# The first expert phase's operands made in the last turn of linear attention

## The chip, the cores and the metric

The kernel runs on one core of a Trainium2 chip. The metric is the device time of one execution in microseconds; the median of the runs of one kernel is compared with that of the other. The core's engines run their own instruction streams side by side and meet at semaphores: TensorE (PE) multiplies and transposes, VectorE (DVE) and ScalarE (ACT) do elementwise work, SyncE (SP) issues the transfers. Every engine takes its instructions in the order in which they were written for it, so a wait holds up all that is queued behind it.

## The reference

Three layers with residuals over 64 sequences of 32 tokens, 512 features (2048 tokens, 16 tiles of 128):

```
x = x + xattn(layernorm(x), ctx_1024)
x = x + attn(layernorm(x))        # below
x = x + ffn(x)                    # 16 blocks, top 4 of a router
# inside attn:
x2 = x + pointwise(conv(x)); q, k, v = x2 @ w_qkv; rope; phi = elu + 1
attn = causal linear attention(phi(q), phi(k), v) @ w_o
x2 = x2 + sigmoid(delta(x2) @ w_gate + b) * attn
h = (x2 - mean) / sqrt(var + 1e-5) * ln_g + ln_b
gw = softmax(h @ w_moe_gate)      # 4 experts, all computed
return x2 + sum_e gw_e * (silu(h @ w1_e + b1) @ w2_e + b2)
```

All arithmetic is float32. A product is made of three fast ones, of a rounded high part ("hi") and the rest ("lo") of each operand: hi*hi, lo*hi, hi*lo (lines 83 to 85).

## The kernel before

`build` calls three stages in turn, each a block whose end all engines wait for: `cross_attention`, `linear_attention` and `feed_forwards`.

`linear_attention` goes over the tokens in 8 chunks of 256 (two tiles), in a loop of turns i = -1 to 7 (CHUNKS is 8). A turn holds the second half of chunk i (scores, heads, reciprocals and their spreading, the output product with w_o, the mix with the gate, x2) and the first half of chunk i+1 (query, key, gate, value), so PE has dense work of chunk i+1 to fill the waits of chunk i. The last turn (i = 7) has only the second half. On PE it is: scores (L741), 8 heads (L758, L762), `spread_reciprocals` (L770), `output` (48 matmuls, L83 to L85), `x2_transposed` (L801). Between them stand DVE and ACT steps: `mask` (L1040), `reciprocals` (L1047, L1049), `delta` (L1056), `normalised` (L1062), ACT's copy to `side_hi` (L916), DVE's `side_lo` (L962), `mix` (L1071, L1073), ACT's copy to `xn` (L942) and `x2_rows` (L1080 to L1087: statistics and residual). SP writes x2 to a scratch in DRAM (`x2_out`, L660), and as soon as the last scores are done it fetches the first up weights of two pairs and the first down weights (L667, L668) into `passing`, whose old content (`heads`) is dead then.

`feed_forwards` takes 20 steps per half of the tokens: a phase is 16 steps of the expert layer (or 4 of the last layer) over 1024 tokens. A step has two up products q0 and q1, each of seven block products after Strassen and Winograd: operands A11, S1, A12, S2, S4, S3, A22 (from the tokens, of 2 x 512 columns each, in `r_hi` and `r_lo`) with weights and sums of weights (`up_hi`, `up_lo`). A block product is 6 matmuls of 512 columns. ACT copies partial results out of PSUM (`copy_first` L1564, `copy_fifth` L1570, `copy_second` L1576), because the next product accumulates on the same bank; DVE adds (`add_first` L1803 and so on); ACT applies SiLU twice (`hidden`, L1583 and L1584); DVE makes the low part (L1824); then the down products run. PE's order in a step is A11, S1, A12, S2, S4, S3 of q0, then A11, S1, A12, S2 of q1, A22 of q0, S4, S3 of q1, down products, A22 of q1, down products. S2 of q1 waits for ACT's `copy_first(q1)`, which stands behind the three `hidden` calls of q0 on ACT.

Ahead of step 0 the first phase's tokens are prepared in this stage: SP loads `ln_g`, `ln_b`, `w_moe` (L1276) and tiles 0 to 7 of x2 (L1277 into `stage`, L1278 into `h_raw`), DVE normalises them (L1716), PE transposes them (`lead_turn`, L1340, eight PSUM banks), ACT scales them into `h_raw` (L1523), PE makes the expert logits (`lead_logits`, L1348: four matmuls a tile with 4 columns against 128 x 128 stationary), DVE forms four sums (L1772 to L1784), ACT and DVE split seven operands (L1536, L1767), and in the same queues the weights of pairs 0 and 1 are summed and split (L1496, L1501; L1669 to L1684) and so are the first down weights (L1648, L1689). The second down weights can be fetched only when the first are split, since both use one raw buffer (`down_weights`, L1298). Tiles 8 to 15 and the later phases are prepared one tile a step (`leads`).

Of the kernel before, what the change touches and what calls it, by code (L numbers as in the profile page):

```python
# [25 lines left out]
P = 128  # L26
# [60 lines left out]

def staged(keep, n):

    return keep["passing"][:, n % 2 * DC * D:(n % 2 + 1) * DC * D].rearrange("p (k n) -> p k n", n=D)  # L90
# [9 lines left out]
def cross_attention(nc, dram, keep):  # L100
    with ExitStack() as stack:
# [39 lines left out]
        eps = fr.sbuf("eps", [P, 1])  # L141
# [415 lines left out]
def linear_attention(nc, dram, keep):  # L557
    with ExitStack() as stack:
# [14 lines left out]
        xc = [fr.sbuf(f"xc{i}", [P, DC, CHUNK]) for i in range(3)]  # L573
        main_hi = fr.sbuf("main_hi", [P, DC, CHUNK], F32R)
        main_lo = fr.sbuf("main_lo", [P, DC, CHUNK], F32R)
        part = fr.sbuf("part", [P, DC, CHUNK])
# [3 lines left out]
        q = fr.sbuf("q", [P, DC, CHUNK])  # L580
        k = fr.sbuf("k", [P, DC, CHUNK])

        exq = fr.sbuf("exq", [P, DC, CHUNK])
        swap = fr.sbuf("swap", [P, DC, CHUNK])
# [16 lines left out]
        eps = fr.sbuf("eps", [P, 1])  # L601
        x2_mv = fr.sbuf("x2_mv", [P, CT, 2])
        x2_stats = fr.sbuf("x2_stats", [P, CT, 6])

        den = scores[0][:, 0:CT, :].rearrange("p t n -> p (t n)")
# [11 lines left out]
        names = ("small_in moe_w_in stage_hi stage_lo eps_set std_done rstd_done heads_zero "  # L617
                 "half_done xn_done xnT_ps xT_done conv_step y_hi_done y_lo_done pw_ps xc_done xc_hi_done xc_lo_done "
# [7 lines left out]
        SMALL = 7  # L626
# [17 lines left out]
        def _(sp):  # L644

            for n in range(1, WO):
# [4 lines left out]
                else:  # L651
                    for t, name in ((w_dw, "w_dw"), (cos, "cos"), (sin, "sin"), (half_b_gate, "b_gate"), (causal, "causal"),
                                    (ones_strip, "ones_strip"), (spread, "spread")):
# [25 lines left out]
        def _(pe):  # L679
# [123 lines left out]

            transpose_norm(0)
            pointwise(0)
            for i in range(-1, CHUNKS):
# [25 lines left out]
                if after:  # L832
                    gates(i + 1)
                if i >= 0:
# [7 lines left out]
        def _(act):  # L842
# [44 lines left out]
            act.wait_ge(s["eps_set"], 1)  # L887
# [8 lines left out]
            act.wait_ge(s["half_done"], 1)  # L896

            for i in range(-1, CHUNKS):
                n, first, after = i + 1, i < 0, i + 1 < CHUNKS
                if after:  # L900
                    xc_high(n)
                    if first:
                        norm_copy(1)
                        own_tap(1)
                        weight_hi(WG)
                if not first:
# [15 lines left out]
                if not first and i + 2 < CHUNKS:  # L922
                    norm_copy(i + 2)
                    own_tap(i + 2)
                if not first:
# [3 lines left out]
                    a.then_inc(s["gate_done"], 1)  # L929
                if after:  # L930
# [1110 lines left out]
```

## Time and profile before

| what | us |
| --- | --- |
| median of 3 runs | 2454.55 (2451.99 to 2454.66) |
| the profiled execution's own time | 2451.62 |
| its span | 2449.8 |
| PE busy | 2349.5 (96% of the span) |
| DVE, ACT busy | 1633.8 (67%), 1133.4 (46%) |
| linear attention ends, feed forwards begins | 714.6 |
| first up product begins on PE | 740.27 |
| S2 of q1 of step 0 begins on PE | about 769.0 |

Times on the axis are from the start of the span. The profile has each engine's busy time, its waits with the instruction that released them, the TensorE clock granted in each stretch (1.00 is 2.4 GHz, 0.50 is 1.2 GHz), and a timeline of instructions. "Busy" on PE is not PE at its peak: a matmul at the lower clock is as busy as one at the higher.

### The profile page before, as it was taken

How to read it: one execution, taken by the hardware profiler on the slowest of the kernel's cores; microseconds unless marked ns; L12 is line 12 of the kernel's file. 1: busy time of each engine (PE TensorE's matmuls, PEld its weight loads, DVE VectorE, ACT ScalarE, POOL GpSimd, SP SyncE). 2: the span in 40 equal slices, each digit the busy share in tenths (PEclk: the TensorE clock that was granted, in tenths of full speed). 3: DMA queues.
4: the chain of work that ended last, by engine and by line, in shares of the span. 5: the costliest groups of instructions: out<-in, count | busy, mean ns of one | idle time of the engine just before them, and what ended most of it. 6: DMA issues, size and time to landing. Idle time of an engine off the chain costs nothing.

```text
span 2449.8 us, 34857 instructions
## 1 busy us (share of the span) xinstructions
PE 2349.5 (96%) x13326; PEld 1935.3 (79%) x13344; DVE 1633.8 (67%) x2654; ACT 1133.4 (46%) x1715; POOL 3.7 (0%) x5
## 2 busy tenths in 40 slices
PE   5999969999968999999999999999999999999999
PEld 3776668989956888888888888888888888777777
DVE  6766567877757566657566696576576666857763
ACT  3333253553445544545453555353444445544452
POOL 0000000000000000000000000000000000000000
PEclk9999989999978999999999999999999999999999
DMA  9776420000021111111111111111111111111211
GB/s 369 289 279 257 155 76 10 10 18 10 10 93 52 56 65 57 56 57 58 47 52 57 58 45 57 52 48 61 43 65 44 53 55 61 48 35 58 80 35 43
DMA packets 49249, 188.38 MB, mean 77 GB/s; under 512 B 7248, under 2 KB 7504, under 8 KB 45008
## 3 DMA queue, kind: packets, MB, share of 16 engines
q1 hardware_dynamic: 49104, 186.36, 21.7%
q8 instruction: 101, 1.65, 0.3%
q14 instruction: 44, 0.36, 0.1%
HBM read 177.95 MB, written 8.39 MB: 76 GB/s over the span
## 4 chain that ended last, share of the span: by engine, by line
PE 66%; DVE 3%; issue 1%; ACT 0%; DMA 0%; SPq 0%; DVEq 0%; ACTq 0%
PE ff_ps_down L83 11%; PE ff_ps_down L85 11%; PE ff_ps_down L84 11%; PE ff_ps_up L83 10%; PE ff_ps_up L85 10%; PE ff_ps_up L84 10%; PE ff_ps_lead L1348 1%; DVE ff_stats L1695 0%; PE ff_ps_lead L1340 0%; PE ff_ps_up L1368 0%; PE ff_ps_up L1348 0%; DVE r_lo L1767 0%; DMA ff_stage<-x_scratch 0%; DVE x_res L1838 0%; DVE ff_down_lo L1689 0%
## 5 line engine op out<-in xcount | busy, mean ns | idle before, releaser
L83 PE MATMUL ff_ps_up<-r_hi,ff_up_hi 128*128 128x512 f32 x1120 | 450.2, 402 | 12.8 <-ACT ff_stage L1564 11.9
L85 PE MATMUL ff_ps_up<-r_hi,ff_up_lo 128*128 128x512 f32 x1120 | 438.4, 391 | 0.0
L84 PE MATMUL ff_ps_up<-r_lo,ff_up_hi 128*128 128x512 f32 x1120 | 437.9, 391 | 0.0
L83 PE MATMUL ff_ps_down<-ff_down_hi,ff_hid_hi 128*128 128x512 f32 x864 | 339.9, 393 | 0.0
L85 PE MATMUL ff_ps_down<-ff_down_hi,ff_hid_lo 128*128 128x512 f32 x864 | 336.6, 390 | 0.0
L84 PE MATMUL ff_ps_down<-ff_down_lo,ff_hid_hi 128*128 128x512 f32 x864 | 336.2, 389 | 0.0
L1843 DVE SCALAR_TENSOR_TENSOR x_res<-ff_ps_down,ff_share,x_res 128x512 f32<-128x512 f32 x256 | 191.6, 749 | 187.2 <-PE ff_ps_down L85 184.9
L1824 DVE TENSOR_TENSOR ff_hid_lo<-ff_stage,ff_hid_hi 128x512 fp32r<-128x512 f32 x320 | 220.5, 689 | 139.5 <-ACT ff_stage L1584 137.3
L83 PEld LDWEIGHTS ff_ps_up<-r_hi,ff_up_hi 128*128 128x128 f32 x1120 | 212.0, 189 | 57.9 <-issue 11.2
L85 PEld LDWEIGHTS ff_ps_up<-r_hi,ff_up_lo 128*128 128x128 f32 x1120 | 211.3, 189 | 45.1
L84 PEld LDWEIGHTS ff_ps_up<-r_lo,ff_up_hi 128*128 128x128 f32 x1120 | 211.7, 189 | 42.5
L1564 ACT ACTIVATE ff_stage<-ff_ps_up 128x512 f32<-128x512 f32 x80 | 46.9, 586 | 413.3 <-PE ff_ps_up L85 413.3
L1583 ACT ACTIVATE ff_hid_hi<-ff_stage,ff_up_bias 128x512 fp32r<-128x512 f32 x240 | 173.5, 723 | 116.4 <-DVE ff_stage L1803 60.6
L85 PEld LDWEIGHTS ff_ps_down<-ff_down_hi,ff_hid_lo 128*128 128x128 f32 x864 | 162.2, 188 | 34.5
L84 PEld LDWEIGHTS ff_ps_down<-ff_down_lo,ff_hid_hi 128*128 128x128 f32 x864 | 162.3, 188 | 33.5
L83 PEld LDWEIGHTS ff_ps_down<-ff_down_hi,ff_hid_hi 128*128 128x128 f32 x864 | 162.4, 188 | 32.8
L1584 ACT ACTIVATE ff_stage<-ff_stage,ff_up_bias 128x512 f32<-128x512 f32 x240 | 170.2, 709 | 0.0
L83 PE MATMUL ff_ps_down<-r_hi,ff_hid_hi 128*128 128x512 f32 x416 | 163.7, 394 | 0.0
L85 PE MATMUL ff_ps_down<-r_hi,ff_hid_lo 128*128 128x512 f32 x416 | 162.1, 390 | 0.0
L84 PE MATMUL ff_ps_down<-r_lo,ff_hid_hi 128*128 128x512 f32 x416 | 161.9, 389 | 0.0
L1501 ACT ACTIVATE ff_up_hi<-ff_sums 128x1024 fp32r<-128x1024 f32 x80 | 84.3, 1053 | 138.9 <-DVE ff_sums L1674 138.9
L1803 DVE TENSOR_TENSOR ff_stage<-ff_ps_up,ff_stage 128x512 f32<-128x512 f32 x80 | 54.9, 686 | 106.6 <-PE ff_ps_up L85 91.5
(271 smaller groups left out, 4208.2 us busy)
## 6 DMA issues: line engine op xcount, KB each, us to landing
passing<-up_w SPq DMA_DIRECT2D x80, 512.0 KB, 3.4
passing<-down_w SPq DMA_DIRECT2D x80, 512.0 KB, 3.4
xa_ctxT<-ctxT SPq DMA_DIRECT2D x16, 2056.0 KB, 8.2
passing<-ctxN SPq DMA_DIRECT2D x8, 2048.0 KB, 13.3
xa_ctxN<-ctxN SPq DMA_DIRECT2D x8, 2048.0 KB, 13.3
passing<-attn_w SPq DMA_DIRECT2D x5, 1024.0 KB, 5.6
x_res<-x SPq DMA_DIRECT2D x4, 1024.0 KB, 11.5
xa_ctxR<-ctxR SPq DMA_DIRECT2D x64, 64.0 KB, 11.3
```

What stands on the lines that cost most here:

```text
L83: pe.matmul(out, w_hi, m_hi, start=first, stop=False, skip_group_check=resumed)
L84: pe.matmul(out, w_hi, m_lo, start=False, stop=False, skip_group_check=resumed)
L85: return pe.matmul(out, w_lo, m_hi, start=False, stop=last, skip_group_check=resumed)
L1348: mm = pe.matmul(lead_bank(i)[:, 0:logits], h_raw[:, DC * g + c, t * P:(t + 1) * P], w[:, c, :], start=c == 0, stop=c == DC - 1)
L1501: act.activation(up_hi[q % 2][:, 3:7], weight_sums, copy).then_inc(s["up_sum_hi"], 1)
L1564: act.activation(stage[0], chain_bank(q)[:], copy).then_inc(s["copied"], 1)
L1583: act.activation(hid_hi[:, g, f, :], src, func, bias=bias)
L1584: act.activation(stage[at], src, func, bias=bias).then_inc(s["hid_hi_done"], 1)
L1803: dve.tensor_tensor(stage[0], ps_2[:], stage[0], ALU.add).then_inc(s["added"], 1)
L1824: dve.tensor_tensor(hid_lo[:, g, f, :], stage[at], hid_hi[:, g, f, :].bitcast(F32), ALU.subtract).then_inc(s["hid_done"], 1)
L1843: a = dve.scalar_tensor_tensor(row, ps_down[t % 3][:], share[:, tile, e:e + 1], row, ALU.mult, ALU.add)
```

## The change

- Tokens: `h_raw` becomes `lead`, a buffer that lives over both stages. In linear attention its quarters serve as `xc[0]`, `q`, `swap` and `k`, which are dead when the first tokens are written there. Another buffer, `lead_x2`, takes the tokens read back; in the earlier turns it is `xc[2]` and `part`.
- SP reads x2 of tiles 0 to 3 back (`lead_in(0)`, 1 MB) at the end of turn 5, and of tiles 4 to 7 (`lead_in(1)`, 1 MB, the same buffer) in the last turn, once the first four are transposed; this read stands ahead of the weight fetches.
- Deviations of tiles 0 to 7 are made in turn 6 (ACT's square root, DVE's reciprocal, `lead_norm(0)`), those of tiles 8 to 15 at the end of step 0 of feed forwards.
- The last turn's PE queue gets `lead_transposed` and `lead_logits` between its own steps, ACT's gets copies and high parts, DVE's gets norm, sums and low parts.
- In feed forwards the whole preparation of tokens is gone. The split of pair 1's sums of weights, the first down weights and the end of the softmax move into step 0, where the first down weights are split only after `copy_second(q0)`.
- `ln_g`, `ln_b`, `w_moe` are loaded with linear attention's small tables (10 instead of 7), `eps` is set once.

```diff
             def x2_out(i):
...
-            for i in range(CHUNKS - 1):
+            for i in range(CHUNKS - 2):
                 x2_out(i)
-
+            sp.wait_ge(s["x2_out"], 16 * (CHUNKS - 2))
+            sp.wait_ge(s["mix_step"], 2 * (CHUNKS - 2))
+            sp.wait_ge(s["y_lo_done"], CHUNKS)
+            lead_in(0)
+            x2_out(CHUNKS - 2)
+
+            sp.wait_ge(s["xnT_ps"], CHUNKS + DC)
+            lead_in(1)
             sp.wait_ge(s["scores_ps"], CT * CHUNKS)
...
+            def lead_transposed(g, c):
+                n = DC * g + c
+                pe.wait_ge(s["xn_done"], CHUNKS + g + 1)
+                if n < 2:
+                    pe.wait_ge(s["gate_x_done"], CHUNKS)
+                else:
+                    pe.wait_ge(s["xT_done"], CHUNKS + n - 1)
+                for t in range(TILES_PER_GROUP):
+                    mm = pe.transpose(ps_b[:, n % 2, t * P:(t + 1) * P], lead_x2[:, t, c * P:(c + 1) * P], ident[:])
+                mm.then_inc(s["xnT_ps"], 1)
+
+            def lead_logits():
+                pe.wait_ge(s["xT_done"], CHUNKS + 2 * DC)
...
+                for u in range(HALF_TILES):
+                    g, t = divmod(u, TILES_PER_GROUP)
+                    for c in range(DC):
+                        mm = pe.matmul(ps_c[:, 0, EXPERTS * u:EXPERTS * (u + 1)], lead[:, DC * g + c, t * P:(t + 1) * P],
+                                       w_moe[:, c, :], start=c == 0, stop=c == DC - 1)
+                mm.then_inc(s["logit_ps"], 1)
...
                             query_part(i + 1, 2 * part_of + 1)
+                        else:
+                            lead_transposed(0, 2 * part_of)
+                            lead_transposed(0, 2 * part_of + 1)
                         for n in range(4 * part_of, 4 * part_of + 4):
                             head(i, n)
                 if after:
                     key_part(i + 1, 0)
                     key_part(i + 1, 1)
+                else:
+                    lead_transposed(1, 0)
+                    lead_transposed(1, 1)
                 if i >= 0:
                     spread_reciprocals(i)
...
+                else:
+                    lead_transposed(1, 2)
+                    lead_transposed(1, 3)
...
                     output(i)
                 if after:
                     gates(i + 1)
+                else:
+                    lead_logits()
                 if i >= 0:
                     x2_transposed(i)
...
@@ scalar, linear attention, in the turn
+                if not after:
...
+                    for c in range(DC):
+                        lead_copy(0, c)
+                    act.wait_ge(s["xT_done"], CHUNKS + DC)
+                    lead_high(0, A11, lead[:, 0:2, :])
+                    lead_high(1, A12, lead[:, 2:4, :])
                 if not first:
                     act.wait_ge(s["heads_ps"], STEPS * (i + 1))
                     act.activation(exq[:], wide(ps_d), copy).then_inc(s["num_done"], 1)
...
+                if not after:
+                    lead_copy(1, 0)
+                    lead_copy(1, 1)
...
+                elif i + 2 == CHUNKS:
...
+                    act.activation(rstd[:, 0:HALF_TILES], mean_var[:, 0:HALF_TILES, 1], ACT.Sqrt, bias=eps[:]).then_inc(s["std_done"], 1)
+                elif not after:
+                    lead_copy(1, 2)
+                    lead_copy(1, 3)
+                    act.wait_ge(s["xT_done"], CHUNKS + 2 * DC)
+                    lead_high(2, A22, lead[:, 6:8, :])
+                    act.wait_ge(s["lead_sum"], 1)
+                    lead_high(3, S1, lead_sums[0])
...
+                if not after:
+                    act.wait_ge(s["lead_sum"], 2)
+                    lead_high(4, S2, lead_sums[1])
+                    act.wait_ge(s["lead_sum"], 3)
+                    lead_high(5, S4, lead_sums[0])
+                    act.wait_ge(s["lead_sum"], 4)
+                    lead_high(6, S3, lead[:, 4:6, :])
@@ vector, linear attention, in the turn
+                    if not after:
+                        lead_low(0, A11, lead[:, 0:2, :])
                     reciprocals(i)
                     delta(i)
+                    if not after:
+                        lead_norm(1)
+                        lead_low(1, A12, lead[:, 2:4, :])
                     normalised(i)
...
+                if not after:
...
+                    lead_total(lead_sums[0], lead[:, 4:6, :], lead[:, 6:8, :], ALU.add)
...
+                    lead_total(lead_sums[1], lead_sums[0], lead[:, 0:2, :], ALU.subtract)
+                    lead_low(2, A22, lead[:, 6:8, :])
+                    lead_low(3, S1, lead_sums[0])
...
+                    lead_total(lead_sums[0], lead[:, 2:4, :], lead_sums[1], ALU.subtract)
+                    lead_low(4, S2, lead_sums[1])
                 if not first:
                     mix(i)
+                if not after:
+                    dve.wait_ge(s["logit_ps"], 1)
+                    lead_total(lead[:, 4:6, :], lead[:, 0:2, :], lead[:, 4:6, :], ALU.subtract)
+                    dve.tensor_copy(share[:, 0:HALF_TILES, :], ps_c[:, 0, 0:HALF_TILES * EXPERTS].rearrange("p (t e) -> p t e", e=EXPERTS))
+                    lead_low(5, S4, lead_sums[0])
+                    lead_low(6, S3, lead[:, 4:6, :])
...
+                elif after:
+                    dve.wait_ge(s["std_done"], 2)
+                    dve.reciprocal(rstd[:, 0:HALF_TILES], rstd[:, 0:HALF_TILES]).then_inc(s["rstd_done"], 1)
...
+                    lead_norm(0)
                 if not first:
                     x2_rows(i)
@@ feed forwards, scalar
                 copy_first(q0)
                 copy_fifth(q0)
-                down_weight_hi(q1)
-                copy_second(q0)
+                if not n:
+                    up_sum_hi(1)
+                    copy_second(q0)
+                    down_weight_hi(0)
+                    down_weight_hi(q1)
+                    act.wait_ge(s["small_in"], 16 * SMALL)
+                else:
+                    down_weight_hi(q1)
+                    copy_second(q0)
                 hidden11(q0)
...
@@ feed forwards, vector, ahead of the steps
             up_sums(0)
-            for i in range(TILES_PER_GROUP):
-                norm(i)
             up_plain_lo(0)
+            softmax_begin(0)
             up_sum_lo(0)
...
             up_sums(1)
             up_plain_lo(1)
```

On DVE step 0 gets `up_sum_lo(1)` ahead of `add_second(q0)`, then `down_weight_lo(0)` and `softmax_end(0)` behind it; at the end of step 0 ACT and DVE make the deviations of tiles 8 to 15.

## Rows read from the trace of the kernel before

**Rows 1.** The page, busy time of each engine (us, share, instructions).
```profile
PE 2349.5 (96%) x13326; PEld 1935.3 (79%) x13344; DVE 1633.8 (67%) x2654; ACT 1133.4 (46%) x1715; POOL 3.7 (0%) x5
```
**Rows 2.** Waits, 640 to 790 us (in total, times, longest).
```profile
PE ff_ps_down L1340 <- DVE ff_stage L1716: 11.9, 1, 11.9
PE ff_ps_up L83 <- ACT ff_stage L1564: 10.4, 1, 10.4
```
**Rows 3.** Waits of PE, 770 to 2449 us.
```profile
PE ff_ps_up L83 <- ACT ff_stage L1564: 1.5, 3, 0.6
```
**Rows 4.** Windows of 2 us: PE, PEld, DVE, ACT, POOL busy, then PEclk, DMA, GB/s.
```profile
698.00:700.00 2.00, 2.00 (x9) 2.00 (x10) 0.00 (x0) 0.27 (x1) 0.00 (x0) 0.50 0.00 0
...
704.00:706.00 2.00, 2.00 (x18) 2.00 (x18) 0.00 (x0) 0.00 (x0) 0.00 (x0) 0.97 0.00 0
...
726.00:728.00 2.00, 1.98 (x9) 1.98 (x10) 1.34 (x3) 2.00 (x7) 0.00 (x0) 0.50 0.65 172
728.00:730.00 2.00, 2.00 (x20) 2.00 (x19) 0.00 (x0) 1.97 (x5) 0.00 (x0) 0.99 0.22 90
...
732.00:734.00 2.00, 2.00 (x11) 2.00 (x11) 0.16 (x1) 2.00 (x7) 0.00 (x0) 0.50 0.01 4
```
**Rows 5.** Timeline of PE in the last turn (start, us, what, idle before).
```profile
690.83 3.49 PE L770 MATMUL la_ps_a<-la_scores,la_spread 128*128 128x256 f32 x8 [2.33 <-DVE la_scores L1049]
697.98 0.58 PE L83 MATMUL la_ps_d<-la_side_hi,la_late_hi 128*128 128x256 f32 x1 [3.66 <-DVE la_side_lo L962]
...
709.24 1.09 PE L801 MATMUL la_ps_a<-identity,la_gate 128*128 128x128 f32 x8 [2.57 <-DVE la_gate L1073]
```
**Rows 6.** Timeline of DVE, last turn and first work of feed forwards.
```profile
682.93 4.87 DVE L1040 TENSOR_TENSOR la_scores<-la_ps_c,la_causal 128x512 f32<-128x512 f32 x8 [2.50 <-PE la_ps_c L741]
...
714.16 0.17 DVE L1087 COPY x_mean_var<-la_x_mv 128x4 f32<-128x4 f32 x1
...
721.60 1.91 DVE L1716 TENSOR_SCALAR ff_stage<-ff_stage,x_mean_var,ff_rstd 128x512 f32<-128x512 f32 x4 [3.66 <-DMA ff_stage<-x_scratch]
...
753.11 1.22 DVE L1689 TENSOR_TENSOR ff_down_lo<-passing,ff_down_hi 128x1024 fp32r<-128x1024 f32 x1
```
**Rows 7.** The transfer of L1277 (tile ff_stage), from issue to landing.
```profile
DMA to landing us min/median/max: 5.5/5.5/5.5
```
**Rows 8.** Timeline of PE at the start of feed forwards.
```profile
722.20 2.82 PE L1340 MATMUL ff_ps_down<-identity,ff_stage 128*128 128x128 f32 x12 [11.86 <-DVE ff_stage L1716]
...
728.78 2.74 PE L1348 MATMUL ff_ps_down<-ff_w_moe,ff_h_raw 128*128 128x4 f32 x24
...
733.05 6.97 PE L1348 MATMUL ff_ps_up<-ff_w_moe,ff_h_raw 128*128 128x4 f32 x32
740.27 0.79 PE L83 MATMUL ff_ps_up<-r_hi,ff_up_hi 128*128 128x512 f32 x1 [0.26 <-DVE ff_share L1721]
...
748.58 0.40 PE L85 MATMUL ff_ps_up<-r_hi,ff_up_lo 128*128 128x512 f32 x1
759.35 0.76 PE L83 MATMUL ff_ps_up<-r_hi,ff_up_hi 128*128 128x512 f32 x1 [10.38 <-ACT ff_stage L1564]
...
768.74 0.40 PE L85 MATMUL ff_ps_up<-r_hi,ff_up_lo 128*128 128x512 f32 x1
```
**Rows 9.** Timeline of ACT in step 0.
```profile
759.58 1.06 ACT L1508 ACTIVATE ff_down_hi<-passing 128x1024 fp32r<-128x1024 f32 x1
...
762.90 1.28 ACT L1583 ACT_TABLE_LOAD   x1
764.20 0.72 ACT L1583 ACTIVATE ff_hid_hi<-ff_stage,ff_up_bias 128x512 fp32r<-128x512 f32 x1
...
768.14 0.58 ACT L1564 ACTIVATE ff_stage<-ff_ps_up 128x512 f32<-128x512 f32 x1
```
**Rows 10.** The page, a transfer of down weights (KB each, us to landing).
```profile
passing<-down_w SPq DMA_DIRECT2D x80, 512.0 KB, 3.4
```
**Rows 11.** Timeline at the start of linear attention.
```profile
311.08 0.17 DVE L1096 TENSOR_SCALAR la_half_b_gate<-la_half_b_gate 128x4 f32<-128x4 f32 x1 [0.21 <-DMA la_spread<-spread]
```

More of the change, by code:

```diff
@@ L85, in three_products, with op_rows @@
     return pe.matmul(out, w_lo, m_hi, start=False, stop=last, skip_group_check=resumed)
+A11, S1, A12, S2, S4, S3, A22 = range(7)
+def op_rows(o):
+    return slice(2 * o, 2 * o + 2)
 def staged(keep, n):
@@ L885, in negative_exp, with lead_copy, lead_high @@
                 act.activation(buf[:], buf[:], ACT.Exp, scale=-1.0).then_inc(steps, 1)
-            act.wait_ge(s["eps_set"], 1)
+            def lead_copy(g, c):
+                n = DC * g + c
+                act.wait_ge(s["xnT_ps"], CHUNKS + n + 1)
+                act.activation(lead[:, n, :], ps_b[:, n % 2, :], ACT.Identity, bias=keep["ln_b"][:, c:c + 1],
+                               scale=keep["ln_g"][:, c:c + 1]).then_inc(s["xT_done"], 1)
+            def lead_high(count, o, src):
+                act.wait_ge(s["gate_ps"], CHUNKS)
+                act.activation(keep["r_hi"][:, op_rows(o), :], src, copy).then_inc(s["lead_hi"], 1)
             act.activation(rstd[:], mean_var[:, :, 1], ACT.Sqrt, bias=eps[:]).then_inc(s["std_done"], 1)
@@ L1084, in x2_rows, with lead_norm, lead_low, lead_total @@
                     dve.bn_aggr(x2_mv[:, t, :], x2_stats[:, t, :]).then_inc(s["x2_stats"], 1)
-                dve.wait_ge(s["x2_stats"], 2 * CT * (i + 1))
+                dve.wait_ge(s["x2_stats"], X2_STEPS * i + 2 * CT)
                 dve.wait_ge(s["x_done"], i + 1)
-                dve.tensor_copy(keep["mean_var"][:, tiles, :], x2_mv[:])
-            dve.memset(eps[:], EPS).then_inc(s["eps_set"], 1)
+                dve.tensor_copy(keep["mean_var"][:, tiles, :], x2_mv[:]).then_inc(s["x2_stats"], 1)
+            def lead_norm(g):
+                dve.wait_ge(s["lead_in"], 16 * (g + 1))
+                for t in range(TILES_PER_GROUP):
+                    u = TILES_PER_GROUP * g + t
+                    a = dve.tensor_scalar(lead_x2[:, t, :], lead_x2[:, t, :], mean_var[:, u, 0:1], rstd[:, u:u + 1], ALU.subtract, ALU.mult)
+                a.then_inc(s["xn_done"], 1)
+            def lead_low(count, o, src):
+                dve.wait_ge(s["lead_hi"], count + 1)
+                dve.tensor_tensor(keep["r_lo"][:, op_rows(o), :], src, keep["r_hi"][:, op_rows(o), :].bitcast(F32), ALU.subtract).then_inc(s["lead_lo"], 1)
+            def lead_total(out, a, b, op):
+                dve.tensor_tensor(out, a, b, op).then_inc(s["lead_sum"], 1)
             dve.wait_ge(s["std_done"], 1)
@@ L1156, in feed_forwards @@
         x, ident, mean_var = keep["x"], keep["ident"], keep["mean_var"]
-        A11, S1, A12, S2, S4, S3, A22 = range(7)
         B11, B21, B22, T1, T2, T3, T4 = range(7)
@@ L1235, in feed_forwards, with led, ops @@
         bias_steps = [n for n in range(steps) if bias_at(n)]
[L1237 to L1243 removed]
+        def led(i):
+            return i + 1 - HALF_TILES
+        def ops(p, o):
+            return 7 * (p - 1) + o + 1
         def chain_bank(q):
@@ L1370, in operand @@
             def operand(n, i, o):
-                if opens[n] and not i:
-                    pe.wait_ge(s["op_lo"], 7 * plan[n][0] + o + 1)
+                if n and opens[n] and not i:
+                    pe.wait_ge(s["op_lo"], ops(plan[n][0], o))
             def step(n):
@@ L1629, in step @@
                     deviations(slice(HALF_TILES * (p - 1), HALF_TILES * p), HALF_TILES * p)
+                if not n:
+                    deviations(slice(HALF_TILES, TILES), 0)
+                    act.activation(shut[:], shut_in[:].rearrange("p g b -> p (g b)"), copy).then_inc(s["shut_done"], 1)
                 if n in soft_at:
@@ L1854, in step @@
                 add_first(q0)
-                down_weight_lo(q1)
-                add_second(q0)
+                if not n:
+                    up_sum_lo(1)
+                    add_second(q0)
+                    down_weight_lo(0)
+                    softmax_end(0)
+                    down_weight_lo(q1)
+                else:
+                    down_weight_lo(q1)
+                    add_second(q0)
                 hidden_lo(q0, 0, 0, 0)
```

215 lines of the change are left out of this document (101 added, 114 removed).

## The prediction

> **What bounds the kernel now.** The page comes first: PE is busy 2349.5 of 2449.8 us, DVE and ACT far less [rows 1]. A change that adds or removes no PE work in the steps can win only what PE stands idle or works at the lower clock. The waits of PE say where that is: from 770 us to the end it waited 1.5 us for a copy of ACT, in three pieces, and hardly for anything else [rows 3]. Between 640 and 790 us it waited 11.9 us for the first normalised tokens and 10.4 us for the first copy of step 0 [rows 2]. So the place to read is the border between the two stages, in the timeline by engine and in windows of 2 us, whose clock column shows 0.50 over most of it [rows 4]. Two marks carry the argument: the first up product starts at 740.27, and the last matmul of A12 of q1 of step 0 at 768.74 [rows 8], so S2 of q1 starts at 768.97. From there PE runs without a break. Whatever the change does is the shift of that second mark, and some small terms.
>
> **The last turn, which gets longer.** The last turn is no dense stage: it is a chain of DVE, ACT and PE steps in which PE idles 2.33, 3.66 and 2.57 us [rows 5]. The idle time is usable only where the added work doesn't stand on the chain. I follow PE's queue as it is written.
>
> 1. Transposes of tiles 0 to 3. Turn 6 has them ready: their read is issued after turn 5, takes 5.5 us [rows 7], and DVE's norm (1.91 us) goes into its 2.50 us of idle time ahead of the masks [rows 6]. 16 transposes at 1.09/8 us each [rows 5] are 2.2 us on PE. The masks pace the heads (4.87/8 = 0.61 us each [rows 6]), and hide about half. Last head: 690.83 - 2.33 = 688.5 before [rows 5], 689.5 after: +1.0.
> 2. Tiles 4 to 7. Their read can't be issued until tiles 0 to 3 are transposed, at about 687.7, since both use one buffer. It takes 5.5 us [rows 7]: 693.2. DVE by then has one low part, the reciprocals and the delta behind it (about 694.1), and needs 1.91 us for the norm [rows 6]: 696.0. PE has had nothing since 689.5; `lead_transposed(1, 0)` stands ahead of the spreading in its queue. Eight transposes at the lower clock, 2.82/12 = 0.235 us each [rows 8], 1.9 us; then the spreading, 3.49 us [rows 5]: it ends at 701.5 instead of 690.83 + 3.49 = 694.3. That is +7.2, and it is the wait that the change adds. Behind it are queued the spreading, the output and x2 on PE, and through them DVE and ACT.
> 3. From the end of the spreading to the output product it was 697.98 - 694.3 = 3.7 us (DVE, ACT, DVE). The second eight transposes go under it at no price; were it not there they would cost 1.9. Output starts at 705.2.
> 4. Output. It took 709.24 - 2.57 - 697.98 = 8.7 us [rows 5], because the clock was 0.50 until about 704 and 0.97 after [rows 4]. Now PE has worked from 696.0 to 703.3 ahead of it, so it may start at the higher clock. Bounds: 5.8 us (48 at 0.12, the pace of its last third) and 8.7. I take 6.3: the end is at 711.5 instead of 706.7, +4.8.
> 5. Logits, ahead of `x2_transposed`. Before, 64 records took from 728.78 to 740.0, 11.2 us: 0.114 us each for 24 at the higher clock, 6.97/32 = 0.218 us for the last 32 [rows 8], as the clock fell to 0.50 while PE worked at nothing else [rows 4]. Bounds: 7.3 us (all at 0.114) and 14 (all at 0.218). I take 10.4, a start at the higher clock like before. The mix (two DVE operations of 1.22) that used to stand here hides under it. Logits end at 721.9.
> 6. x2: eight transposes at the lower clock, 1.9 us, instead of 1.09: PE ends at 723.8 instead of 710.3. ACT must first make the last high part (1.06 [rows 9]), DVE the last sum and two low parts (1.22 each [rows 6]), ahead of the copy and `x2_rows`; that adds about 0.8. The stage ends at 728.7 instead of 714.3 [rows 6]: **+14.3**.
>
> **Feed forwards, which starts sooner after the border.** Of 25.6 us between the border (714.65) and the first product (740.27 [rows 8]) there remain DVE's four sums of weights (1.5 us, which stood there), plain low part (0.95), softmax begin (0.4) and low part of sums (1.2): 4.0 us. First product: 733.0 instead of 740.27. A11, S1 and A12 need no more waits, S2 and what follows neither, as `copy_first` and `copy_fifth` stand first on ACT. PE does 30 block matmuls at 0.43 us (lower clock, [rows 8]: 18 from 740.27 to 748.98 less one pause) and then 0.23: S4 of q0 ends some 10.0 us after the first product.
>
> Then a chain begins that used to lie under the preparation. The first down weights are split only behind `copy_second(q0)`, low part behind `add_second`: 0.7 + 1.22 us [rows 6]. SP may fetch the second ones only then: 3.4 us [rows 10]. ACT waits for them with its whole queue behind: 1.06 us for their high part, 1.28 for the SiLU table, 764.20 to 768.72 = 4.5 us for three `hidden` and `copy_first(q1)` [rows 9], 0.2 to PE. Sum 12.3: S2 of q1 starts 22.3 us after the first product, PE having stood some 7 us after A12 of q1. Before it was 768.97 - 740.27 = 28.7. So it starts at 755.3: **-13.7** against 768.97.
>
> **Small terms.** PE comes out of that stall at 0.50 where it had 1.00. Before, one such stretch lasted 2.9 us (759.35 to about 762.2) and one 6 (697.98 to 704); half is lost: bounds 1.4 and 3, I take +2.3. The square root for tiles 8 to 15 makes ACT load the SiLU table again in step 1; three waits of at most 0.6 us [rows 3] are the nearest rows: +0.5 (0 to 1.3). Three more small loads ahead of the tables' semaphore, for which DVE waited until 311.08 [rows 11]: 0 to 1.4 us, +0.4. The table loads of turn 6 (two of 1.28) and the later x2 rows of that turn lie in idle time of ACT and of DVE. The weight fetches in the last turn come some 4 us later and are wanted 30 us after: nothing.
>
> **Sum.** -13.7 + 2.3 + 0.5 + 0.4 = -10.5. The profiled execution had 2451.6 us, so 2441.1; the median of the runs lies 2.9 higher, so 2444 by it. I say 2443.
>
> Two rules of the Trainium skill are weighed. The clock rose from 0.50 to 0.99 at 728 [rows 4], when PE had done nothing but transposes since 722.20 [rows 8]. "TensorE: Matmul & The Clock Gate", Part 4: PE-mode transpose, says that a transpose doesn't count as work for the clock; by that rule the output product would start at the lower clock after the transposes, take 8.7 us instead of 6.3, and the time would be 2445. The row speaks against it here. And the first SiLU began 0.02 us after its table load of 1.28 [rows 9]. "ScalarE: Activation LUTs", What ACT_TABLE_LOAD costs, puts a switch at about 2.66 us with a drain; by it the chain of step 0 would be 1.4 longer. The row shows no such drain behind this load.
>
> **The rivals.**
> - *Milder last turn* (0.22). The second read lands earlier, or PE keeps the higher clock through spreading and logits: 3 us less for the logits, 1.7 for the spreading, about 1 elsewhere. Gain 13 to 18, some 2437. For it: PE works more densely there. Against: 6.5 us without work from 689.5 to 696.
> - *The stall only moves* (0.27). The change does what it says, but the tokens weren't what PE waited for: the last turn at the lower clock in output and logits (+2.4, +3.6) and a chain in step 0 that is 1 or 2 us longer eat most. Gain 0 to 7, some 2448. For it: the 10.4 us of [rows 2] were a wait for ACT's queue, which still holds all weights. The skill's two rules point this way.
> - *Slower* (0.08). The second read lands so late that the last turn pays more than the border gives. The border gives 25.6 - 4.0 = 21.6 and 28.7 - 22.3 = 6.4, less 3.2 of small terms: 24.8 us; the turn costs 14.3. From 10.5 us more on it is slower. The read would have to land 16 us after its issue instead of 5.5, behind a write of x2 or among the weight fetches, or with 6 us of lower clock 10 us. At 15 us more than forecast: 2459. Against it: it is issued ahead of these fetches.
> - The forecast, gain 7 to 13: 0.43.
>
> **How the numbers follow.** About 0.2%, 4.9 us, is what a measurement of this kernel can tell from no change. Faster by more: 0.43 + 0.22 + 0.10 of the second rival = 0.75. Within: the other 0.17. Slower: 0.08. The range reaches from the gain of 20 to about none: 2434 to 2453.
>
> **What would show it.** In the profile after: PE idle before its second group of transposes, 6 to 7 us, released by DVE's norm, and that by the transfer; the spreading behind it; logits between output and x2 with the clock falling in them; the border at about 728.7; first product 4 us behind it; one stall of PE in step 0 of some 7 us, released by ACT's `copy_first` (L1564's successor), with ACT idle for a transfer of down weights. Wrong would be a border before 722 or after 733, no stall in step 0, or any new wait of PE in the turns before the last.

## The result and the profile after

| | us |
|---|---|
| before, median of 5 runs beside the changed kernel | 2454.66 (2451.99 to 2456.31) |
| after, median of 5 runs | 2445.16 (2442.76 to 2447.23) |
| ratio, with its 95% interval | 0.9962 (0.9951 to 0.9973) |
| profiled execution after: its time, its span | 2442.76, 2441.0 |

The kernel is 0.38% faster, 9.5 us, with 95% bounds of 6.6 and 12.0 us. The forecast was 2443 us, 11.6 below the 2454.6 of the kernel before, from terms that add up to 10.5. The page of the kernel after, busy time of each engine, to be read beside [rows 1]:

```profile
PE 2347.3 (96%) x13326; PEld 1932.6 (79%) x13344; DVE 1633.0 (67%) x2646; ACT 1130.3 (46%) x1694; POOL 3.7 (0%) x5
```

PE does the same 13326 instructions in 2.2 us less. Its idle time fell from 100.3 us to 93.7 (span less busy). So the time came out of PE's idle time and its clock, as the forecast held. The waits of the kernel after between 640 and 790 us, with the total, the times and the longest, answer to [rows 2]:

```profile
PE ff_ps_up L83 <- DVE ff_up_lo L1814: 9.0, 1, 9.0
...
PE ff_ps_up L83 <- ACT ff_stage L1699: 6.8, 1, 6.8
PE la_ps_b L844 <- DVE la_lead_x L1201: 6.6, 1, 6.6
...
ACT ff_down_hi L1643 <- DMA passing<-down_w: 5.1, 1, 5.1
```

The same view of PE alone, from 770 us to the end, answers to [rows 3]:

```profile
PE ff_ps_up L83 <- ACT ff_stage L1699: 1.5, 3, 0.6
```

Before there were 11.9 us for the tokens and 10.4 for the first copy. Now there are 9.0 at the border, 6.8 in step 0, and 6.6 inside the last turn, which is new. The steps behind are as they were: 1.5 us in three pieces. The timeline of PE shows where the three waits lie (start, length, what, idle before), together with the other marks of the stretch:

```profile
685.18 1.95 PE L772 MATMUL la_ps_c<-passing,lead 128*32 128x128 f32 x64
...
699.52 1.97 PE L844 MATMUL la_ps_b<-identity,la_lead_x 128*128 128x128 f32 x8 [6.57 <-DVE la_lead_x L1201]
701.28 3.23 PE L801 MATMUL la_ps_a<-la_scores,la_spread 128*128 128x256 f32 x8
704.35 1.04 PE L844 MATMUL la_ps_b<-identity,la_lead_x 128*128 128x128 f32 x8
708.18 0.58 PE L83 MATMUL la_ps_d<-la_side_hi,la_late_hi 128*128 128x256 f32 x1 [2.79 <-DVE la_side_lo L1069]
...
737.07 0.79 PE L83 MATMUL ff_ps_up<-r_hi,ff_up_hi 128*128 128x512 f32 x1 [8.96 <-DVE ff_up_lo L1814]
758.46 0.79 PE L83 MATMUL ff_ps_up<-r_hi,ff_up_hi 128*128 128x512 f32 x1 [6.79 <-ACT ff_stage L1699]
```

Linear attention does not begin at the same place in the two traces: its first table load starts at 305.13 before and at 307.94 after, and between 305.1 and 309.5 in the nine traces of this study, although the work ahead of it was left alone. Absolute times would mix this drift of 2.8 us in. So I measure from the start of the last scores, 681.78 before and 685.18 after. The forecast's marks are put on the same axis by taking 681.78 off them.

| mark, us behind the last scores | before | forecast | after |
|---|---|---|---|
| last head of the mask chain ends | 6.7 | 7.7 | 7.8 |
| second transposes start | none | 14.2 | 14.3 |
| output product starts | 16.2 | 23.4 | 23.0 |
| output product ends | 24.9 | 29.7 | 31.5 |
| logits end | none here | 40.1 | 41.0 |
| linear attention ends on DVE | 32.5 | 46.9 | 47.6 |
| first up product starts | 58.5 | 51.2 | 51.9 |
| S2 of q1 of step 0 starts | 87.2 | 73.5 | 73.3 |

The spans are bridged in full: the border gives 13.9 (87.2 - 73.3); the way from the first table load to the scores is 0.6 longer (377.24 for 376.65); the rest behind S2 is 1.7 longer (1682.5 for 1680.8); the later start of linear attention is 2.8. -13.9 + 0.6 + 1.7 + 2.8 = -8.8, and 2449.8 - 2441.0 is 8.8. Of the 0.6, 0.5 lies ahead of the scores of the stage's second chunk (108.60 and 109.14 behind the first table load). From these to the last scores it takes 268.05 before and 268.10 after, so the turns before the last got no new wait, as forecast. Ahead of that point the traces scatter: the seven with the changed kernel's code there have 109.1 to 111.1. Without the drift the change is worth 11.6 in these two traces, and 9.5 by the medians; single traces can differ by this much.

### The profile page after: what moved, and what is told of

Its sections match the earlier page's. It is cut to its first block, busy times and chain, and to the rows that moved or that the text cites. A ratio compares the mean times of both kernels' runs of the same rounds, so it can differ in the third digit from the quotient of the medians.

```text
span 2441.0 us, 34825 instructions
## 1 busy us (share of the span) xinstructions
PE 2347.3 (96%) x13326; PEld 1932.6 (79%) x13344; DVE 1633.0 (67%) x2646; ACT 1130.3 (46%) x1694; POOL 3.7 (0%) x5
## 4 chain that ended last, share of the span: by engine, by line
PE 66%; DVE 3%; issue 1%; ACT 1%; DMA 0%; ACTq 0%; DVEq 0%
PE ff_ps_down L83 12%; PE ff_ps_down L85 11%; PE ff_ps_down L84 11%; PE ff_ps_up L83 10%; PE ff_ps_up L85 10%; PE ff_ps_up L84 10%; PE ff_ps_lead L1488 1%; DVE ff_stats L1825 0%; PE ff_ps_lead L1480 0%; PE ff_ps_up L1508 0%; ACT ff_stage L1719 0%; DVE x_res L1974 0%; DVE ff_down_lo L1819 0%; DVE x_res L1972 0%; DVE ff_up_lo L1814 0%
## 5 line engine op out<-in xcount | busy, mean ns | idle before, releaser
L1979 DVE SCALAR_TENSOR_TENSOR x_res<-ff_ps_down,moe_share,x_res 128x512 f32<-128x512 f32 x256 | 191.8, 749 | 187.1 <-PE ff_ps_down L85 184.7
L1699 ACT ACTIVATE ff_stage<-ff_ps_up 128x512 f32<-128x512 f32 x80 | 46.9, 586 | 414.9 <-PE ff_ps_up L85 414.8
## 6 DMA issues: line engine op xcount, KB each, us to landing
xa_ctxR<-ctxR SPq DMA_DIRECT2D x64, 64.0 KB, 11.3
```

Source lines behind the costliest of these rows:

```text
L1699: act.activation(stage[0], chain_bank(q)[:], copy).then_inc(s["copied"], 1)
L1979: a = dve.scalar_tensor_tensor(row, ps_down[t % 3][:], share[:, tile, e:e + 1], row, ALU.mult, ALU.add)
```

## The experiments

All but the last are edits of the changed kernel. Gains in text are by ratios, each to runs of the kernel before on the same chip, times 2454.6 us; an interval of a ratio is some 3 to 4 us to either side, so a gain of 4 us over the change stands on the marks of the traces and not on the times alone.

### What ends the new wait of 6.6 us

Theory A: DVE's queue ends it. The norm of the second tokens stands behind the reciprocals and the delta. Its rival: the transfer ends it, since one buffer holds both halves and the second read must wait for the first transposes. The trace of after alone has the two less than 1.2 us apart: the read is issued at 691.10 and lands 5.4 us later, at 696.5; the delta ends at 697.6. SP's queue, the transfer's time to landing, and DVE's timeline of the kernel after:

```profile
691.10 0.36 SPq L684 DMA_DIRECT2D la_lead_x<-x_scratch  x1
...
DMA to landing us min/median/max: 5.4/5.4/5.4
...
693.23 1.23 DVE L1207 TENSOR_TENSOR r_lo<-lead,r_hi 128x1024 fp32r<-128x1024 f32 x1 [1.88 <-ACT r_hi L963]
694.38 0.42 DVE L1154 TENSOR_SCALAR la_scores<-la_ps_a 128x256 f32<-128x256 f32 x1
694.83 1.75 DVE L1156 RECIPROCAL la_scores<-la_scores 128x256 f32<-128x256 f32 x1
696.50 1.13 DVE L1163 TENSOR_TENSOR la_gate<-la_gate_x 128x992 f32<-128x992 f32 x1
697.58 0.51 DVE L1201 TENSOR_SCALAR la_lead_x<-la_lead_x,x_mean_var,la_rstd 128x512 f32<-128x512 f32 x1
```

The first experiment reads the second tokens into two other dead buffers, so that the read no longer waits for the transposes, and leaves DVE's order.

```diff
-            sp.wait_ge(s["xnT_ps"], CHUNKS + DC)
+            sp.wait_ge(s["x_done"], CHUNKS - 1)
+            sp.wait_ge(s["x2_out"], 16 * (CHUNKS - 1))
+            sp.wait_ge(s["scores_ps"], CT * CHUNKS)
             lead_in(1)
```

> Edit: tiles 4 to 7 of x2 are read into two buffers that are dead as soon as the last scores are done, so the read starts some 4 us earlier than in the changed kernel (after the scores instead of after the transposes of tiles 0 to 3); nothing else moves, DVE's order stays. Theory A (DVE's queue ends the wait: the read had landed at 691.1 + 5.4 = 696.5 us, and the norm began at 697.6, right behind the delta): norm and second group of transposes begin at the same distance from the start of the scores as before the edit, the time changes by less than 1 us (2445). Theory B (PE waits for the transfer, as my forecast told it): norm and transposes come 4 us sooner, the time falls by 4 us (2441).

Measured: 2444.17 us (2441.13 to 2446.81), ratio 0.9956 (0.9938 to 0.9973), not to be told from the change itself. The read was issued 2.1 us behind the scores instead of 5.9; its second half landed 4.5 us after its issue (690.93), 7.0 behind the scores, and the norm began at 12.4 as before. The timelines of SP's queue, of DVE and of PE in this run:

```profile
690.53 0.36 SPq L690 DMA_DIRECT2D la_xn<-x_scratch  x1
690.93 0.47 SPq L690 DMA_DIRECT2D passing<-x_scratch  x1
...
699.78 1.13 DVE L1173 TENSOR_TENSOR la_gate<-la_gate_x 128x992 f32<-128x992 f32 x1
700.87 0.51 DVE L1211 TENSOR_SCALAR la_xn<-la_xn,x_mean_var,la_rstd 128x512 f32<-128x512 f32 x1
...
702.80 0.69 PE L854 MATMUL la_ps_b<-identity,la_xn 128*128 128x128 f32 x2 [6.57 <-DVE passing L1211]
```

PE idles 6.57 us as before, to the hundredth, and the transposes stand 14.34 us behind the scores (at 688.46 here) in both. An earlier read alone gives nothing that can be told from zero, so the transfer is not what ends the wait: theory A. The second experiment moves the norm ahead of the reciprocals on top of that.

```diff
                     if not after:
+                        lead_norm(1)
                         lead_low(0, A11, lead[:, 0:2, :])
                     reciprocals(i)
                     delta(i)
                     if not after:
-                        lead_norm(1)
                         lead_low(1, A12, lead[:, 2:4, :])
```

> Edit: as the kernel with the early read, and DVE normalises tiles 4 to 7 right behind the masks, ahead of the first low part, the reciprocals and the delta. Theory A: norm begins about 5 us sooner than in the changed kernel, the second group of transposes too, and the spreading is then bound by the reciprocals, which come 3 us later than they did (698.0 instead of 694.8 at their start), so it starts about 3 us sooner than now: 2441 to 2442. Theory B (the read alone mattered): no gain over the early read alone. The output product (8.6 us now, at the lower clock for its first 6) may stay as it is.

Its ratio is 0.9946 (0.9933 to 0.9958), 3.9 us better than the change; six of its executions lie between 2438.5 and 2443.5. The seventh, the profiled one, took 5723 us, and why is not known; its trace is not used, and the same kernel was profiled once more:

> The kernel with the early read and the norm behind the masks again, for a trace at its usual time (its timed runs lay at 2438.5 to 2443.5). Theory A: measured from the start of the last scores, the norm begins at +7.5 instead of +12.4 us, the second group of transposes at +9.5 instead of +14.3, the spreading, bound by the reciprocals, at about +13 instead of +16.1, the output product at +20 instead of +23. Theory B: spreading and output where they were.

That one took 2439.66 us. DVE's and PE's timelines (scores at 685.80):

```profile
692.81 1.00 DVE L1211 TENSOR_SCALAR la_xn<-la_xn,x_mean_var,la_rstd 128x512 f32<-128x512 f32 x2 [0.84 <-DMA passing<-x_scratch]
693.73 1.00 DVE L1211 TENSOR_SCALAR passing<-passing,x_mean_var,la_rstd 128x512 f32<-128x512 f32 x2
...
694.78 0.44 PE L854 MATMUL la_ps_b<-identity,la_xn 128*128 128x128 f32 x2 [1.22 <-DVE passing L1211]
...
698.04 3.06 PE L811 MATMUL la_ps_a<-la_scores,la_spread 128*128 128x256 f32 x8 [2.16 <-DVE la_scores L1166]
...
704.76 0.38 PE L83 MATMUL la_ps_d<-la_side_hi,la_late_hi 128*128 128x256 f32 x1 [2.18 <-DVE la_side_lo L1079]
```

Now the transfer does end DVE's wait, by 0.84 us. The transposes start 9.0 behind the scores instead of 14.3, the output product 19.0 instead of 23.0. What is left ahead of the spreading is 2.16 us for the reciprocals, about the 2.33 of [rows 5]. Of 5.3 us of transposes only 4 reach the output product, because the spreading has a wait of its own. The norm moved ahead without the early read was not run. With the read of the kernel after, which lands 11.3 us behind the scores (696.5 - 685.18), it could start at most 1.1 us sooner than at 12.4.

### What the chain of down weights costs

```diff
             up_plain_lo(1)
+            down_weight_lo(0)
             for n in range(steps):
...
                     up_sum_hi(1)
-                    copy_second(q0)
-                    down_weight_hi(0)
                     down_weight_hi(q1)
+                    copy_second(q0)
```

The first down weights are split ahead of the steps (their high part likewise on ACT), so that the second ones can be fetched early.

> Edit: the first down weights are split ahead of step 0 (ACT behind the exponentials, DVE behind the plain low part of pair 1), so that the second ones can be fetched some 7 us sooner; in step 0 the high part of the second ones stands ahead of copy_second again. My theory: the new stall of PE in step 0 (6.8 us ahead of S2 of q1, released by ACT's copy) goes, S2 of q1 starts 14 us after the first product instead of 21.4, and the cold restart behind it (1.7 us) goes too: 7 to 9 us less, 2437. Rival (the stall is the chain of SiLU, copies and adds on ACT and DVE, which the clock and the later start bring anyway): at most 1 or 2 us less.

Measured: 2434.81 us (2431.15 to 2436.17), ratio 0.9920 (0.9907 to 0.9933), 10.3 us better than the change. The waits of PE in this kernel from 745 us to the end; the 0.5 us in the second row stand in the traces of before and after as well:

```profile
PE ff_ps_up L83 <- ACT ff_stage L1699: 1.5, 3, 0.6
PE ff_ps_lead L1488 <- ACT lead L1662: 0.5, 1, 0.5
```

SP's queue in it, the second fetch of down weights, and PE's first product and S2 of q1:

```profile
737.70 0.33 SPq L1437 DMA_DIRECT2D passing<-down_w  x1
...
734.13 0.80 PE L83 MATMUL ff_ps_up<-r_hi,ff_up_hi 128*128 128x512 f32 x1 [8.96 <-DVE ff_up_lo L1814]
...
749.33 0.50 PE L83 MATMUL ff_ps_up<-r_hi,ff_up_hi 128*128 128x512 f32 x1
```

Against these, SP's queue and ACT in the timeline of the kernel after, which show the chain as it was forecast: fetch, 3.4 us, high part, table, hidden, copy.

```profile
748.12 0.33 SPq L1437 DMA_DIRECT2D passing<-down_w  x1
...
751.53 1.06 ACT L1643 ACTIVATE ff_down_hi<-passing 128x1024 fp32r<-128x1024 f32 x1 [5.08 <-DMA passing<-down_w]
752.61 1.28 ACT L1718 ACT_TABLE_LOAD   x1
753.90 0.72 ACT L1718 ACTIVATE ff_hid_hi<-ff_stage,ff_up_bias 128x512 fp32r<-128x512 f32 x1
...
757.84 0.57 ACT L1699 ACTIVATE ff_stage<-ff_ps_up 128x512 f32<-128x512 f32 x1
```

The fetch goes out 3.6 us behind the first up product (734.13) instead of 11.05, and the wait of 6.8 us is gone; S2 of q1 starts 15.2 us behind the first product (749.33), where it took 21.4. That is 6.2 of the 10.3. PE does not stop there, so its clock isn't lost either: from S2 on it takes 1681.0 us for the change's 1682.5, 1.5 less. The edit's own share is thus 7.7 us, within the 7 to 9 expected. Another 1.9 us lies ahead of the first product (49.95 behind the scores for 51.89), where the edit touches nothing: in this trace the output product ran at the higher clock. That share is chance, and the interval is wide enough for it.

### What the logits cost in the turn

```diff
-                for u in range(HALF_TILES):
-                    g, t = divmod(u, TILES_PER_GROUP)
-                    for c in range(DC):
-                        mm = pe.matmul(ps_c[:, 0, EXPERTS * u:EXPERTS * (u + 1)], lead[:, DC * g + c, t * P:(t + 1) * P],
-                                       w_moe[:, c, :], start=c == 0, stop=c == DC - 1)
...
-                    dve.tensor_copy(share[:, 0:HALF_TILES, :], ps_c[:, 0, 0:HALF_TILES * EXPERTS].rearrange("p (t e) -> p t e", e=EXPERTS))
+                    dve.memset(share[:, 0:HALF_TILES, :], 0.0)
```

> Edit: the expert logits of tiles 0 to 7 are left out (shares of these tiles are then those of equal logits, so the output is not the reference's); the rest is the changed kernel. It measures what they cost where they now stand, between the output product and the transposes of x2. My theory: PE starts these transposes when the mix is done, 2.7 us after the output, instead of 9.5 us after it: 6.8 us less up to the border, less 0 to 1 us for the last low parts of DVE, so 2438 to 2440. Rival (DVE's sums and low parts bind there, logits are hidden under them): 2 us less or none.

Measured: 2436.56 us (2434.36 to 2438.31), ratio 0.9927 (0.9911 to 0.9944), 8.6 us better. PE's timeline without them:

```profile
720.54 1.06 PE L832 MATMUL la_ps_a<-identity,la_gate 128*128 128x128 f32 x8 [2.67 <-DVE la_gate L1174]
731.00 0.79 PE L83 MATMUL ff_ps_up<-r_hi,ff_up_hi 128*128 128x512 f32 x1 [9.40 <-DVE ff_up_lo L1807]
```

The transposes of x2 come 34.5 behind the scores for 41.0, the first product 45.0 for 51.9. So 9.5 us of logits cost 6.9: PE would have stood 2.67 us of it anyway, for the same mix of DVE that it waited 2.57 for in [rows 5]. The wait of 6.88 us in step 0 stays. The logits of tiles 0 to 3 need nothing of the second half, so they can stand where PE waits for the second tokens:

```diff
+                    lead_logits(0)
                     lead_transposed(1, 0)
...
-                    lead_logits()
+                    lead_logits(1)
```

> Edit: the logits of tiles 0 to 3 move from behind the output product to behind the last head, where PE stands idle for 6.6 us; those of tiles 4 to 7 stay. My theory (9.5 to 11.2 us of logits lie on the chain of x2, the idle time ahead of the second group of transposes is free, PE's work in it may keep the clock up): 4 to 6 us less up to the border, 2439 to 2441. Rival (what they give is lost again, as the output product starts at the lower clock either way and DVE's sums bind): less than 2 us.

Measured: 2437.83 us (2435.41 to 2438.82), ratio 0.9939 (0.9925 to 0.9952), 5.6 us better. PE's timeline:

```profile
699.21 1.97 PE L844 MATMUL la_ps_b<-identity,la_lead_x 128*128 128x128 f32 x8 [2.90 <-DVE la_lead_x L1202]
...
730.55 0.80 PE L83 MATMUL ff_ps_up<-r_hi,ff_up_hi 128*128 128x512 f32 x1 [8.95 <-DVE ff_up_lo L1815]
```

In this timeline of PE its wait falls from 6.57 to 2.90, while the transposes stay at 14.33 behind the scores: the first half of the logits cost nothing there. The second half took 4.3 us behind the output product, and the first product comes at 45.7 for 51.9.

### All of it together

The early read, the norm behind the masks, the split logits and the early down weights in one kernel. New is only the reciprocals' place, ahead of the low part:

```diff
                     if not after:
-                        lead_low(0, A11, lead[:, 0:2, :])
+                        lead_norm(1)
                     reciprocals(i)
+                    if not after:
+                        lead_low(0, A11, lead[:, 0:2, :])
                     delta(i)
```

> Edit: early read of tiles 4 to 7 and norm behind the masks, the reciprocals ahead of the first low part, logits in two halves, first down weights split ahead of step 0. If the four parts are independent, as my theory has it (each takes work or a wait off another stretch of one chain), their gains add: 3 to 5 for the read and the order of DVE, 4 to 6 for the logits, 8 to 10 for the down weights (2434.8 measured alone against 2445.2): 2425 to 2430. Rival (they overlap: the reciprocals bind the spreading whatever is done, and the clock takes back what a denser last turn gives): 2431 to 2435, hardly better than the early down weights alone.

Measured: 2423.16 us (2420.77 to 2424.13), ratio 0.9881 (0.9865 to 0.9896). That is 29.2 us below the kernel before and 19.9 below the change; the three alone had 3.9, 10.3 and 5.6, in sum 19.8. They add as closely as intervals of 3 to 4 us can tell, and each takes another piece of PE's time. The new place of the reciprocals was not run by itself, and in this trace the output product ran at the higher clock, 5.9 us for the 8.5 of the kernel after. PE's waits between 640 and 800 us in it:

```profile
PE ff_ps_up L83 <- DVE ff_up_lo L1826: 8.9, 1, 8.9
PE la_ps_d L83 <- DVE la_side_lo L1080: 3.8, 2, 3.0
PE la_ps_b L83 <- DVE la_main_lo L1122: 0.5, 1, 0.5
```

What remains is the border itself: the 8.9 us from the transposes of x2 over the last sum, x2's rows and the low parts of the weights. DVE's last sum waits only 0.57 us for the logits here, where it was 7.00 in the kernel after, so DVE's own queue is what is left.

### Three small loads at the start of linear attention

The kernel before, with the three more loads of a few bytes ahead of the tables' semaphore and nothing else.

```diff
-        SMALL = 7
+        SMALL = 10
```

> Edit: the kernel before with three more small loads (the same three, into a spare buffer) ahead of the semaphore of linear attention's tables, and nothing else. From the start of that stage (ACT's first table load) to the start of the last scores the kernel before takes 376.6 us, the changed one 377.2. My theory (the three loads delay the tables by 0.4 to 1.4 us): 377.0 to 377.4. Rival (they are hidden, the 0.6 us comes from elsewhere): 376.6 to 376.8. The total is not told apart by one run.

One run: 2455.76 us, where nine runs of the kernel before lay between 2450.57 and 2455.24. That tells nothing of a few tenths. DVE's timeline, 6.47 us behind the first table load (309.23), where it was 5.95 before [rows 11]:

```profile
315.70 0.17 DVE L1099 TENSOR_SCALAR la_half_b_gate<-la_half_b_gate 128x4 f32<-128x4 f32 x1 [0.74 <-DMA la_extra<-w_moe]
```

ACT's first work that needs these tables started at 6.47 too, for 6.08 before and 6.61 after. So the loads delay that place by 0.4 to 0.5 us, with the transfer named as the releaser. That it reaches the end is not shown. The stage's first scores start 57.87 us behind the first table load before and 58.24 here, but between 57.55 and 58.42 in the seven traces with the changed kernel's loads. From the first table load to the last scores it takes 376.65 before, 377.24 after and 377.73 here, outside both ranges expected, and up to 379.2 with the changed kernel's code. A cost of half a microsecond can't be told from this scatter.

## Why the forecast was right, step by step, and where it missed

**What bounds it, and the border.** Right: the forecast for S2 of q1 was 13.7 us earlier, and it is 13.9. Its three parts held as well: the longer turn 14.3, measured 15.0 (732.76 - 685.18, less 714.33 - 681.78); the border to first product 4.0, measured 4.3 from DVE's last instruction (737.07 - 732.76) and 4.0 from the first work behind the border (733.07); from there to S2 22.3, measured 21.4. In the last part S4 of q0 ends 9.2 us after the first product, for 10.0, as only ten matmuls ran at the lower clock; the chain behind it took 12.2 for 12.3. The forecast wrote "30 block matmuls at 0.43", which would give 12.9; its 10.0 is nearer to the 18 of the row at that pace and 12 at 0.23, 10.5.

That the whole came out within 0.2 us is in part luck. The output product took 2.2 us more than forecast; its earlier start (0.4), the logits (0.9) and the last part (0.9) gave that back. In absolute times the border stands at 732.8 to 733.1, at the edge of what was named wrong (after 733). But 3.4 us of that is the later start of the last scores, and on the axis of the kernel before it is 729.4.

**Step 1 and 2, the wait in the last turn.** The sizes held (1.0 and 14.2 for 1.1 and 14.3). The working had DVE's delta end after the landing, and so DVE as what sets the norm; yet the last part of the forecast named the transfer as the norm's releaser, and the slower rival was built on a late read. The releaser is the step that failed: the read had landed 1.1 us before the norm began. The early read alone, which moved neither norm nor transposes, shows that DVE's order decided; with the norm moved ahead as well the transposes came 5.3 us sooner.

**Step 4, the output product.** This is the term that was mis-sized: 6.3 us, measured 8.5 (716.66 - 708.18). I took it that PE would start it at the higher clock because it had worked from the second transposes on. The windows of the kernel after (PE, PEld, DVE, ACT, POOL busy, then PEclk), beside [rows 4]:

```profile
702.00:704.00 2.00, 2.00 (x6) 1.55 (x6) 0.00 (x0) 0.30 (x1) 0.00 (x0) 0.50 0.00 0
704.00:706.00 2.00, 1.38 (x11) 1.04 (x9) 1.23 (x1) 0.19 (x1) 0.00 (x0) 1.00 0.00 0
706.00:708.00 2.00, 0.00 (x0) 0.00 (x0) 1.10 (x1) 2.00 (x3) 0.00 (x0) 0.85 0.00 0
708.00:710.00 2.00, 1.82 (x8) 1.83 (x9) 1.85 (x3) 1.77 (x3) 0.00 (x0) 0.50 0.00 0
```

The clock was high, and fell again in the 2.79 us in which PE waited for the low part of the side. The forecast had left out that this pause stands between. But it isn't the rule either: the kernel with the early down weights has the same code and the same pause of 2.79 us here, and its windows read

```profile
702.00:704.00 2.00, 1.92 (x13) 1.53 (x11) 0.92 (x1) 0.00 (x0) 0.00 (x0) 0.99 0.00 0
704.00:706.00 2.00, 0.00 (x0) 0.00 (x0) 0.88 (x2) 1.66 (x3) 0.00 (x0) 1.00 0.00 0
706.00:708.00 2.00, 1.29 (x10) 1.29 (x11) 1.88 (x2) 1.80 (x3) 0.00 (x0) 1.00 0.00 0
```

There the product took 5.9 us. With the early read, the same code up to here and the same pause, it took 7.2 us. So the term was 5.9, 7.2 or 8.5 by the execution, and what decides stays open; the bounds of 5.8 and 8.7 held, and a point near the lower one was not justified. The 8.7 of the kernel before is such a draw too: in the trace of the three small loads, with the same code there, the product took 7.1 to 7.3. The time of 8.5 is near the 8.7 that the price of the transposes' rule gave, but not for that reason: both traces have the clock at 0.99 or more once transposes and spreading are over. By "TensorE: Matmul & The Clock Gate", Part 4: PE-mode transpose, in the Trainium skill, these sixteen transposes would not have counted as work for the clock. Here they ran together with the spreading, so this stretch doesn't test it; the rise to 0.99 behind nothing but transposes [rows 4, rows 8] still speaks against it.

**Step 5 and 6.** The logits took 9.5 for 10.4, the transposes of x2 1.95 for 1.9. In the other kernels all 64 took from 8.0 us (3.7 and 4.3, split) to 11.1, so this term, too, hangs on where the clock stands and not on their number.

**Small terms.** The start at the lower clock behind the stall was 1.7 for 2.3. Counted matmul by matmul from S2 on, the kernel after is 1.8 us behind after 12 of them and 1.9 behind 100 us later, so the SiLU table load in step 1 costs at most 0.1, for 0.5, and PE's waits from 770 us on are the same three pieces. The small loads delayed their place by 0.5 for 0.4, but no cost at the end is shown for them; the 0.6 up to the last scores is within the scatter of like traces. Together 0.6 + 1.7 = 2.3 for 3.2. The first SiLU of the kernel after starts 1.29 us after its table load (752.61, 753.90): no drain behind the load here either. "ScalarE: Activation LUTs", What ACT_TABLE_LOAD costs, in the Trainium skill has 2.66 us with a drain for such a switch; the measured 1.29 decides.

**The rivals.** In one sense the stall did move: for the 22.3 us of PE's waits in [rows 2] the profile after has 22.4 (9.0 + 6.8 + 6.6). But the other pieces shrank: the waits of 2.33, 3.66 and 2.57 us in the turn [rows 5] became one of 2.79, since new work fills them, and the products from the first one to S2 took 14.6 us without their waits (21.4 - 6.8) for 18.3 before (28.7 - 10.4), as fewer of them ran at the lower clock. Of that rival's three prices one came nearly in full, the output (+2.2 of 2.4); the logits (9.5, less than forecast, for +3.6) and 1 or 2 us more for the chain (21.4 for 22.3) did not, so its gain of 0 to 7 didn't either. Logits at its price would have made 5 of the 9.5 us (9.5 - 0.9 - 3.6), so the clock in that stretch kept it out as much as the mechanism did. The milder turn failed at the clock: the logits took 0.9 less than forecast where it wanted 3. The slower case failed at its condition: the read landed 5.4 us after its issue and was not late.

## What to carry to other kernels

Work that is put into an idle stretch of one engine needs the queues of the engines that feed it: here a faster transfer alone gave nothing, and together with another place of the norm in DVE's queue 4 us. When a border is emptied, look at what had been hidden under it; the chain of split, fetch, split and table load that came out cost 7.7 us by the marks (10 by the times) and was mended by moving two splits. A piece that is independent of the late data (half of the logits) belongs at the point where the engine waits for it.

## What the hardware showed

The granted clock is no function of the code here. After the same idle time of 2.79 us the output product began at 0.50 in one trace and at 1.00 in another, 2.6 us apart. It also fell while PE was busy all the time, on matmuls of 4 columns, as in [rows 4]. The kernel after, in the logits:

```profile
718.00:720.00 2.00, 2.00 (x20) 2.00 (x19) 1.31 (x2) 0.00 (x0) 0.00 (x0) 1.00 0.00 0
720.00:722.00 2.00, 2.00 (x16) 2.00 (x15) 0.00 (x0) 0.00 (x0) 0.00 (x0) 0.76 0.00 0
722.00:724.00 2.00, 2.00 (x11) 2.00 (x11) 0.00 (x0) 0.00 (x0) 0.00 (x0) 0.50 0.00 0
```

And the start of a stage whose code was left alone moved by up to 4.3 us between traces. A comparison of two traces in absolute times would have laid 2.8 us of that on the change.
